# A two-stage graph network on one core: edge groups stored while grouping runs, and read back as sets by index

**Trace summary.** One profiled execution on the slowest core, in us unless ns is written; L12 is line 12 of the kernel. 1 busy time (PEld: TensorE's weight loads), 2 busy tenths in 40 slices (PEclk: granted clock), 3 DMA queues, 4 the chain that ended last, 5 costly groups with the idle time before them and its releaser, 6 DMA issues.

```text
span 14141.4 us, 239248 instructions
## 1 busy us (share of the span) xinstructions
PE 6081.8 (43%) x74518; PEld 4739.1 (34%) x74519; DVE 9349.9 (66%) x10636; ACT 2416.0 (17%) x6205; POOL 5998.1 (42%) x6123
## 2 busy tenths in 40 slices
PE   0555555552015655555555656567622222222222
PEld 0333333331004455445544544453222222222221
DVE  4888888888019888988998998897333333333333
ACT  0000000000006611661265126511100000000000
POOL 6000000000767700770176027500377777777776
PEclk9655555555555599559855985697555555555555
DMA  3111111100017787778777877786311011101101
GB/s 110 59 36 36 36 36 36 36 24 13 4 35 258 262 289 244 264 256 304 247 263 263 301 244 262 268 301 222 134 7 7 7 7 7 7 7 7 7 7 8
DMA packets 624438, 1740.66 MB, mean 123 GB/s; under 512 B 189896, under 2 KB 308642, under 8 KB 624130
## 3 DMA queue, kind: packets, MB, share of 16 engines
q1 hardware_dynamic: 344112, 1242.46, 26.9%
q0 software_dynamic: 266464, 496.67, 11.5%
q10 hardware_dynamic: 13810, 0.91, 0.1%
HBM read 1089.71 MB, written 649.56 MB: 123 GB/s over the span
## 4 chain that ended last, share of the span: by engine, by line
DVE 28%; POOL 20%; PE 17%; issue 15%; DMA 14%; DVEq 3%; ACT 2%; SPq 0%; ACTq 0%; POOLq 0%
POOL arena L759 15%; DVE arena L1149 7%; DMA edge_feature_rows<-arena,staged_to 7%; PE ps L1517 5%; DVE arena L965 4%; POOL group_records L723 3%; DMA arena<-group_source_rows 3%; PE ps L1420 3%; DMA arena<-node_relation_table,arena 3%; DVE arena L964 2%; PE ps L1429 2%; DVEq L1161 2%; DVE arena L1138 2%; ACT arena L1324 2%; PE ps L1412 2%
## 5 line engine op out<-in xcount | busy, mean ns | idle before, releaser
L759 POOL DMA_INDIRECT arena<-node_relation_table,arena x3180 | 3015.3, 948 | 1964.2 <-issue 1964.2
L1138 DVE TENSOR_SCALAR arena<-arena,pcol 128x3968 bf16<-128x3968 uint8 x572 | 2485.1, 4345 | 277.9 <-DMA arena<-group_source_rows 138.9
L747 POOL DMA_INDIRECT edge_feature_rows<-arena,staged_to x2288 | 2207.0, 965 | 816.7 <-issue 499.5
L1570 PE MATMUL ps<-arena 128*128 128x32 bf16 x19080 | 927.9, 194 | 3070.8 <-issue 2484.4
L1502 PE MATMUL ps<-arena 128*128 x18304 | 1698.4, 273 | 1212.2 <-ACT arena L1324 821.5
L1149 DVE TENSOR_TENSOR arena<-iota_h,block_dst 128x4096 bf16<-128x4096 bf16 x888 | 2031.7, 2288 | 131.3 <-issue 98.6
L1570 PEld LDWEIGHTS ps<-arena 128*128 128x128 bf16 x19080 | 838.5, 108 | 3160.9 <-issue 3158.0
L1502 PEld LDWEIGHTS ps<-arena 128*128 128x128 bf16 x18304 | 1371.7, 134 | 1539.3 <-issue 1533.5
L1517 PE MATMUL ps<-arena 128*128 128x98 bf16 x28416 | 1443.8, 208 | 1019.5 <-DVE arena L1149 933.0
L1324 ACT CAST arena<-ps 128x784 bf16<-128x784 f32 x2288 | 1843.0, 817 | 0.3
L1243 DVE COPY arena<-arena 128x15 int32 x212 | 39.6, 187 | 2684.9 <-DMA arena<-node_relation_table,arena 2684.9
(11 more groups left out here) (269 smaller groups left out, 6685.4 us busy)
## 6 DMA issues: line engine op xcount, KB each, us to landing
arena<-edge_feature_rows SPq DMA_DIRECT2D x888, 784.0 KB, 4.6
arena<-group_source_rows SPq DMA_DIRECT2D x572, 512.0 KB
edge_feature_rows<-zero_row SPq DMA_DIRECT2D x25, 3920.0 KB, 13.5
node_relation_table<-arena SPq DMA_DIRECT2D x98, 765.0 KB, 3.5
arena<-node_relation_table,arena POOLq DMA_INDIRECT x3180, 2.4
edge_feature_rows<-arena,staged_to POOLq DMA_INDIRECT x2288
arena<-in_edge_attr SPq DMA_DIRECT2D x25, 1000.0 KB, 6.4
group_records<-arena POOLq DMA_INDIRECT x500, 2.1
```

Of the source, the lines that this page charges most:

```text
L747: pool.indirect_dma_start(edge_rows, bass.IndirectOffsetOnAxis(ap=staged_to[:, par, j:j + 1], axis=0), got[:, par, j, :], None).then_inc(s ...
L759: pool.indirect_dma_start(rows2[:, h, u, :], None, tab2, bass.IndirectOffsetOnAxis(ap=staged[:, h, u:u + 1], axis=0)).then_inc(s_rows[h], 16)
L1138: v.tensor_scalar(oh_src[:, par, 0:most, 0:P], rows[:, 0:most, :], pcol1[:, 0:1], None, ALU.is_equal)
L1570: last = pe.matmul(ps_flat[:, bass.ds(spans[k] * (S * H) + w * H, H)], hot, parts[:, h, part, u + k, :], start=False, stop=False, skip_gro ...
```

**Old kernel.**

| | before |
|---|---|
| time, median of 2 runs | 14139.15 us (14136.74 to 14141.55) |
| the profiled execution: time, span | 14143.23 us, 14141.4 us |
| busy: VectorE, TensorE, GpSimd, ScalarE | 9349.9, 6081.8, 5998.1, 2416.0 us |
| moved by DMA | 1740.66 MB, mean 123 GB/s |

**Computes.**

```python
x = _layernorm(x + _L0_gnn_ref(...), axis=-1)
x = _layernorm(x + _L1_gnn_ref(...), axis=-1)

# in _L0_gnn_ref, four times (16->32->32->32->16 features, relu but for the last):
def _gcn_layer(nodes, senders, receivers, update_fn):
    n = update_fn(nodes)
    num_nodes = n.shape[0]
    ones = jnp.ones(senders.shape[0], dtype=n.dtype)
    sender_deg = jax.ops.segment_sum(ones, senders, num_segments=num_nodes)
    receiver_deg = jax.ops.segment_sum(ones, receivers, num_segments=num_nodes)
    n = n * jax.lax.rsqrt(jnp.maximum(sender_deg, 1.0))[:, None]
    n = jax.ops.segment_sum(n[senders], receivers, num_segments=num_nodes)
    n = n * jax.lax.rsqrt(jnp.maximum(receiver_deg, 1.0))[:, None]
    return n

# in _L1_gnn_ref
W_rel = jnp.matmul(w_comp, V).reshape(num_rels, in_dim, out_dim)
h_src = h[src]
e = jnp.concatenate([h_src @ Ws.T, he @ Ws.T, h[dst] @ Ws.T], axis=1) @ Wa.T
msg = jnp.einsum('ei,eio->eo', h_src, W_rel[rel_type]) * e
h_out = jax.ops.segment_sum(msg, dst, num_segments=n_nodes)
```

**Modification.** The edge order of the one-hot matrices turns round: the element within a superchunk (25) is now outside, the one-hot position (98, 128, 32 or 96) innermost and contiguous; values to compare are stored doubled and read in pairs. The rank matmuls are 25 plus 25 of 98 columns rather than 5 plus 5 of 490, summed in PSUM, so that a copy by ScalarE replaces a VectorE reduction. Each source window gets its own area of 65,536 rows in the DRAM table, and places beyond the real groups go to spare rows behind them; a group's row is then known within its batch, and GpSimd stores a batch's 20 sets of records once that batch is placed. The table, (98 x 65536 + 64000) x 36 bytes = 233.5 MB, is zeroed by 12 DMAs on ScalarE's queue near the start. The final places, the default fill and the single table load go away; five indirect DMAs load the sets, which are masked by a bitwise AND, and default numbers are added. Some semaphores are merged. The diff below leaves out declarations and the renaming of semaphores.

```diff
     pair_span_dram = nc.dram_tensor("pair_spans", (BLOCKS, P), I32).ap()
     wrel_dram = nc.dram_tensor("relation_weights", (D * R, DO), F32).ap()
-    group_raw = nc.dram_tensor("group_records", (TT * P * P + NREAL, RAWF), F32).ap()
+
+    SPARE = WINDOWS * AREA
+    group_raw = nc.dram_tensor("group_records", (SPARE + NREAL, RAWF), F32).ap()
     lo_rows = nc.dram_tensor("group_source_rows", (TT * P, GE * P), U8).ap()
     edge_rows = nc.dram_tensor("edge_feature_rows", (NREAL + T1 * P, ROWG), BF16).ap()
...
         recb = carve(2 * PIECE * 4).rearrange("p (a s f) -> p a s f", a=2, s=BSUP)
         sd = carve(2 * PIECE, I32).rearrange("p (a k) -> p a k", a=2)
         sd_lo = carve(2 * PIECE, I32).rearrange("p (a k) -> p a k", a=2)
         sd_hi = carve(2 * PIECE, I32).rearrange("p (a k) -> p a k", a=2)
         hi_b = carve(PIECE + 1, BF16)
-        lo_b = carve(PIECE + 1, BF16)
-        vals = carve(3 * PIECE + 1, BF16)[:, 0:3 * PIECE].rearrange("p (a k) -> p a k", a=3)
-        phi_b = carve(PIECE + 1, BF16)
-        sk_b = carve(PIECE + 1, BF16)
+
+        hi_d, lo_d, phi_d, sk_d = (carve(2 * PIECE, BF16).rearrange("p (k t) -> p k t", t=2) for _ in range(4))
+        vals = carve(3 * 2 * PIECE, BF16).rearrange("p (a k t) -> p a k t", a=3, t=2)
         tri = carve(SUP * SUP + 1, BF16)[:, 0:SUP * SUP].rearrange("p (a b) -> p a b", a=SUP)
         rank_in = carve(PIECE)
         pos = carve(PIECE)
         pos_i = carve(PIECE, I32)
         phi_i = carve(PIECE, I32)
         sk_i = carve(PIECE, I32)
-        oh_w = carve(BSUP * WINDOWS * SUP, BF16).rearrange("p (s w k) -> p s w k", s=BSUP, k=SUP)
-        oh_lo = carve(2 * P * SUP, BF16).rearrange("p (a n k) -> p a n k", a=2, k=SUP)
-        oh_p = carve(2 * P * SUP, BF16).rearrange("p (a n k) -> p a n k", a=2, k=SUP)
-        oh_s = carve(2 * SLOTS * SUP, BF16).rearrange("p (a n k) -> p a n k", a=2, k=SUP)
-        oh_v = carve(2 * 3 * SLOTS * SUP, BF16).rearrange("p (a v n k) -> p a v n k", a=2, v=3, k=SUP)
+        oh_w = carve(BSUP * WINDOWS * SUP, BF16).rearrange("p (s k w) -> p s k w", s=BSUP, k=SUP)
+        oh_lo = carve(2 * P * SUP, BF16).rearrange("p (a k n) -> p a k n", a=2, k=SUP)
+        oh_p = carve(2 * P * SUP, BF16).rearrange("p (a k n) -> p a k n", a=2, k=SUP)
+        oh_s = carve(2 * SLOTS * SUP, BF16).rearrange("p (a k n) -> p a k n", a=2, k=SUP)
+        oh_v = carve(2 * 3 * SLOTS * SUP, BF16).rearrange("p (a k v n) -> p a k v n", a=2, v=3, k=SUP)
         looked_flat = carve(WINDOWS * SUP)
-        looked = looked_flat.rearrange("p (w k) -> p w k", k=SUP)
+        looked = looked_flat.rearrange("p (k w) -> p k w", k=SUP)
         same = looked_flat[:, 0:ceil_div(BSUP * SUP * SUP, 2)].bitcast(BF16)[:, 0:BSUP * SUP * SUP].rearrange(
             "p (s a b) -> p s a b", s=BSUP, a=SUP)
         feat_flat = feat[:, :, :].rearrange("p w f -> p (w f)")
...
+            sp.wait_ge(s_key_st, 16)
             sp.dma_start(first_dram.rearrange("(p q) -> p q", q=CQ), first[0:CP, :]).then_inc(s_key_st, 16)
-            sp.wait_ge(s_fill_sb, 1)
-            fill_rows = group_raw[0:TT * P * P, :].rearrange("(a t g) f -> t a g f", a=TT, t=P)
-            sp.dma_start(fill_rows, turned_raw).then_inc(s_prefill, 16)
-            sp.wait_ge(s_place, 1)
-            sp.wait_ge(s_key_st, 16)
+            sp.wait_ge(s_sc_free, NSUP + 2)
+            sp.wait_ge(s_hist, 1)
+            sp.wait_ge(s_key_st, 32)
             sp.dma_start(first_all, first_dram.rearrange("(a c) -> a c", a=1).to_broadcast((P, CHUNKS))
                          ).then_inc(s_key_ld, 16)
             sp.wait_ge(s_wt, 1)
             sp.dma_start(pair_span_dram, span_t[:, :]).then_inc(s_wt_st, 16)
-            sp.wait_ge(s_raw, 16 * NSUP * SETS)
-            sp.dma_start(turned_raw, fill_rows).then_inc(s_turn_ld, 16)
             sp.wait_ge(s_lo, 1)
             sp.dma_start(lo_rows.rearrange("(a t) n -> t a n", a=TT),
...
@@ -711,19 +713,30 @@
                     pool.wait_ge(s_srt_out, k * 16 + 16)
                     pool.sem_inc(s_srt_free, 1)
 
-            pool.wait_ge(s_sc, NSUP + 2)
-            pool.memset(turned_raw, 0.0).then_inc(s_pool, 1)
+            pool.wait_ge(s_stack, 16 * 6)
+            pool.iota(raw[:, :, :, GE], [[NGRP, NSUP], [1, SETS]], base=0, channel_multiplier=SETS,
+                      allow_small_or_imprecise_dtypes=True).then_inc(s_pool, 1)
             pool.wait_ge(s_pool, 5)
-            pool.iota(turned_raw[:, :, :, GE], [[P * P, TT], [1, P]], base=NREAL, channel_multiplier=P,
-                      allow_small_or_imprecise_dtypes=True).then_inc(s_fill_sb, 1)
-            pool.wait_ge(s_prefill, 16)
-            pool.wait_ge(s_place, 1)
+            pool.wait_ge(s_fill, 16 * FILLS)
             for s in range(NSUP):
+                if s % BSUP == 0:
+                    pool.wait_ge(s_place, s // BSUP + 1)
+                    pool.wait_ge(s_sc_free, s + BSUP + 2)
                 for a in range(SETS):
                     pool.indirect_dma_start(group_raw, bass.IndirectOffsetOnAxis(
                         ap=place_i[:, s * SETS + a:s * SETS + a + 1], axis=0), raw[:, s, a, :], None).then_inc(s_raw, 16)
 
+            pool.wait_ge(s_hist, 1)
+            pool.iota(spare, [[P * P, TT], [1, P]], base=NREAL, channel_multiplier=P,
+                      allow_small_or_imprecise_dtypes=True).then_inc(s_spare, 1)
             pool.wait_ge(s_raw, 16 * NSUP * SETS)
+            pool.wait_ge(s_place, PIECES + 1)
+            set_rows = group_raw.rearrange("(r g) f -> r (g f)", g=P)
+            for a in range(TT):
+                pool.indirect_dma_start(turned_raw[:, a, :, :].rearrange("p g f -> p (g f)"), None, set_rows,
+                                        bass.IndirectOffsetOnAxis(ap=set_at_i[:, a:a + 1], axis=0)
+                                        ).then_inc(s_turn_ld, 16)
+
             pool.wait_ge(s_blk, 1)
             pool.wait_ge(s_cidx, 1)
...
@@ -893,7 +905,18 @@
 
             c0 = state["n"]
             TB = BSUP * 2
-            LB = 4 + 1 + 2 + 4 + 1 + BSUP * 2 + 4 + BSUP * 2 + 4 + BSUP
+            LB = 3 + 4 + 1 + 2 + 4 + 1 + BSUP * 2 + 4 + BSUP * 2 + 4 + BSUP
+
+            def paired(a):
+                return a.rearrange("p k (n t) -> p k n t", t=2)
+
+            def mark_each(dest, values):
+
+                n = dest.shape[2]
+                return v.tensor_tensor(
+                    paired(dest), iota_h[:, 0:n].rearrange("p (n t) -> p n t", t=2)[:, None, :, :].to_broadcast(
+                        (P, SUP, n // 2, 2)),
+                    values[:, :, None, :].to_broadcast((P, SUP, n // 2, 2)), ALU.is_equal)
 
             def batch(i, h):
...
                 link(v.tensor_scalar(sd_lo, sd, P - 1, None, ALU.bitwise_and))
-                v.tensor_scalar(vals[:, 0, :], sd_lo[:, 0, :], 1.0, None, ALU.add)
-                v.tensor_scalar(vals[:, 1, :], sd_hi[:, 1, :], 1.0, None, ALU.add)
-                v.tensor_copy(vals[:, 2, :], sd_lo[:, 1, :])
-                v.tensor_copy(lo_b[:, 0:PIECE], sd_lo[:, 0, :])
+                v.tensor_scalar(vals[:, 0, :, :], wide(sd_lo[:, 0, :, None], 2), 1.0, None, ALU.add)
+                v.tensor_scalar(vals[:, 1, :, :], wide(sd_hi[:, 1, :, None], 2), 1.0, None, ALU.add)
+                v.tensor_copy(vals[:, 2, :, :], wide(sd_lo[:, 1, :, None], 2))
+                v.tensor_copy(lo_d, wide(sd_lo[:, 0, :, None], 2))
+                v.tensor_copy(hi_d, wide(sd_hi[:, 0, :, None], 2))
                 link(v.tensor_copy(hi_b[:, 0:PIECE], sd_hi[:, 0, :]))
                 his = hi_b[:, 0:PIECE].rearrange("p (s k) -> p s k", s=BSUP)
                 link(v.tensor_tensor(same, his[:, :, :, None].to_broadcast((P, BSUP, SUP, SUP)),
                                      his[:, :, None, :].to_broadcast((P, BSUP, SUP, SUP)), ALU.is_equal))
 
-                def read_ranks(j):
-                    m = 5 * h + j
-                    v.wait_ge(s_rb, i * TB + (m + 1))
-                    last = v.tensor_reduce(ranks[:, j, :, :],
-                                           ps[:, 2 * (m % 2):2 * (m % 2) + 2, 0:5 * WINDOWS].rearrange("p a (w k) -> p a w k", k=5),
-                                           AX_X, ALU.add)
-                    last.then_inc(s_rb_free, 1)
-
                 for j in range(BSUP):
                     m = 5 * h + j
                     cols = slice(j * SUP, (j + 1) * SUP)
                     v.wait_ge(s_hd, i * TB + (m + 1))
-                    v.tensor_tensor(oh_w[:, j, :, :], iota_b[:, 0:WINDOWS, :],
-                                    hi_b[:, None, cols].to_broadcast((P, WINDOWS, SUP)), ALU.is_equal).then_inc(s_ohw, 1)
+                    mark_each(oh_w[:, j, :, :], hi_d[:, cols, :]).then_inc(s_ohw, 1)
                     v.wait_ge(s_hd, i * TB + (m + 4))
-                    v.tensor_tensor(oh_lo[:, m % 2, :, :], iota_b,
-                                    lo_b[:, None, cols].to_broadcast((P, P, SUP)), ALU.is_equal).then_inc(s_ohlo, 1)
-                    if j:
```

(175 more changed lines are left out.)

37 lines of the change are left out of this document (12 added, 25 removed).

**Predicted.** The prediction took VectorE and TensorE alternating in one chain, then serial work, as the bound. Gains of 740, 225 and 150 us sum to about 1115 us: 14139 - 1115 + 125 = 13150 us, range 12930 to 13620 us.

**Effect.** The kernel now needs 5.5% less time.

The changed kernel takes 13356.94 us (median of 2 runs, 13355.26 to 13358.62) against 14139.15 us before: a ratio of 0.9447, with a 95% interval of 0.9406 to 0.9487. It is faster by 782 us. The span of the profiled execution is 13356.7 us.

What follows compares the result with a forecast made beforehand.

Steps and rivals of the forecast that it cites:

- The stretch behind the batches: After the last batch: places and stores go or hide under the batches, 80 to 90 us of other work stays; removes about 740 us.
- The reduction in the lookup: VectorE in the batches: the strided reduction of 4.51 us becomes contiguous at about 2.7 us, 125 times, gaining 225 us.
- TensorE in the batches: Contiguous rank and tally matmuls save 1.8 us per superchunk, 125 times; some 150 us reach the chain after the doubled copies.
- a contiguous matmul takes 93 ns: Rank and tally matmuls in the batches: 75 contiguous ones at 93 ns take 7.0 us per superchunk.
- The start: Before the batches: zeroing 233.5 MB slows the attribute loads of the pieces by 100 to 150 us; 125 us in the sum.
- the less likely case: Before the batches: ScalarE is held on its queue until descriptors are taken, so first rank copies and batches start 400 us late.
- the forecast's own rate: Zeroing near the start: 3920 KB in 13.5 us, so 800 us for 233.5 MB.
- The slower case: Zeroing at a fifth of the rate blocks ScalarE; batches start near 4000 us, about 16700 us; slower by over 2%: chance 0.04.

**Why the prediction was right in direction and 207 us too fast.**

The time is 13357 us. The forecast was 13150 us, with a range of 12930 to 13620 us. It summed 1115 us of gains and 125 us of loss at the start. Measured were 1451 us of gains in the batches and the stretch behind them, and 668 us of loss at the start. Two terms were mis-sized, in opposite directions: the gain in the batches was about 300 us too small and the loss at the start 540 us too small. That the sum came within 207 us owes something to their partly cancelling, and so to luck.

**The stretch behind the batches: 740 us forecast, 772 us measured. Right.** This is the largest part of the gain and the main cause of the outcome. The places were worked out for 178 us and 500 stores issued for 647 us after the last batch; now the places are known within each batch, and the stores run while VectorE works on the next. The stretch fell from 918 to 146 us. With the stores alone held back until the last batch, it grew again to 726 us, and the kernel took 14048.6 us.

**The reduction in the lookup: 225 us forecast and measured.** From 4.51 to 2.71 us, 125 times. The estimate by elements from a contiguous reduction in the same trace was exact. The Trainium skill, "Vector Engine (DVE) Microarchitecture Reference", section 5.2, says that a VectorE port streams at the full rate only in runs of at least two adjacent 4-byte words that start on an 8-byte boundary. The trace agrees: 1.84 ns per element at a step of 25 words (4.51 us for 2450), 1.10 ns contiguous.

**TensorE in the batches: 150 us forecast, about 450 us measured (679 less 225).** The step that missed said that a contiguous matmul takes 93 ns. That is busy time by count in a GCN layer's gather, whose matmuls have the same 98 columns, but where the clock is low for much of the time: in the changed kernel's trace 0.56 of 2.4 GHz is granted between 4000 and 4200 us, and 32 of these matmuls in a row take 3.25 us at 1.2 GHz. In the batches the rank and tally matmuls take 56 to 59 ns on average, and a stream of 25 takes 1.29 us at 2.4 GHz, which four of the five superchunks get, and 2.2 us at 1.2 GHz. So a superchunk, 128 x 25 edges, needs 4.35 us of TensorE and not 7.0 us; before it was 8.8 us. As TensorE sets the pace in this part of a batch, the part fell from 54.0 to 37.2 us, which is 420 us in 25 batches.

The forecast had no term for VectorE's reduction of the ranks (1.18 us per superchunk), which ScalarE's copy replaced. After the change VectorE needs 1.43 + 1.82 us per superchunk for the two one-hot matrices, and TensorE runs at one superchunk in 3.38 us. With the reduction still on VectorE it would be 4.43 us, and VectorE would set the pace. By this estimate up to 1.05 us per superchunk, 130 us in all, hang on that part of the change; no run puts the reduction back.

Two runs showed which operand had been slow. With only the tally's stationary operand (the one loaded as weights) back at a stride of 25 elements, the tally took 74 ns per matmul, against 56 ns contiguous and 183 ns before. With only the moving operand (the one streamed through) of the slot matmuls strided, they took 170 ns, nearly as in the kernel before (174 ns), against 87 ns contiguous. A strided matmul gained little from the clock: before the change a tally matmul at 2.4 GHz took 182 ns and a slot matmul at 1.2 GHz 169 ns. The Trainium skill, "SBUF — State Buffer", in its section "Door 1: The DMA port swizzle (why `[64,N]` ≈ `[32,N]`)", says that each access that crosses to a new line of 16 bytes pays a penalty. For the moving operand, whose elements lay 50 bytes apart, the trace agrees (83 ns per matmul); for the stationary one at the same step the price was only 18 ns, so the measurement decides.

**The start: 125 us forecast, 668 us measured.** The prediction named the mechanism that struck, ScalarE held on its queue, but called it the less likely case, put it at 400 us and left it out of the sum. That is the step that missed here. The 12 zeroing DMAs took ScalarE 930 us to issue (by the forecast's own rate the whole zeroing would have taken 800 us), and the two loads of `x` behind them another 86 us. Since this change also makes ScalarE copy every superchunk's ranks, the batches waited for it from 536 to 1029 us. The packing of the edges into pieces, which comes first, ended at 536 instead of 361 us, as its loads landed after 13.6 instead of 6.4 us. The forecast put this at 100 to 150 us, and it was 175 us. But it lies within the time in which ScalarE was held and is no loss of its own: when the zeroing came after the pieces, these ended at 362 us, but ScalarE was then held until 1379 us, and the kernel took 13715.6 us. With the same 233.5 MB spread over gaps of ScalarE's work the batches started at 388 us, and the kernel took 12748.91 us (0.901 of before). So the bytes are nearly free, and what costs is who is held while they are issued, and when. The Trainium skill, "DMA: Bandwidth & Descriptors", section "Issuing engines are not separate DMA queues", says that DMAs of all engines interleave on the same 16 DMA engines, and that the time a sequencer needs to initiate one is usually small beside the DMA itself. For the first half the trace agrees (the attribute loads, 13.6 instead of 6.4 us); for the second the measurement decides: here initiating one held ScalarE 77 us, about as long as its 19.5 MB take at the 272 GB/s of that stretch (72 us, an estimate).

**The slower case did not come.** It was a zeroing at a fifth of the forecast rate that blocks ScalarE, with 16700 us. The blocking came, the low rate did not. Over the 1029 us the DMA engines moved 272 to 281 GB/s, near the rate of the small zeroing DMAs before (297 GB/s, an estimate from 3920 KB of 1024 bytes in 13.5 us).
